# Nine dense tiles for eight, slot sums on VectorE, and other places for the mask gathers in a four-layer graph kernel

## What was changed

Tile 7 becomes dense (`HEAD` 8), so 9 tiles are dense and 23 sparse, with 172 slots a layer. The plan spreads the slot tiles with 3.1 us a step for 4.1, and takes a slot tile 3 steps after its beginning for 4. The sums over the slots are a reduction on VectorE into `sum_s` in SBUF for TensorE products into `ps_e`. In layer 0 GpSimd waits for `node0` (made once all rows are in) only before the first mask gather, and for the first part of the rows before the first gathers. Mask 1 is gathered in layer 0 (after tile 9) and mask 2 at step -6 of layer 1; mask n, from 3 on, is gathered at step 8n - 11, where it was 8n - 7. ScalarE makes mask 0 within its loop of layer 0 and mask 1 just behind it. The two counting helpers follow from ND being odd.

```diff
@@ -80,7 +80,7 @@
         self.steps = seen + count * steps
 
 
-HEAD = 7
+HEAD = 8
 
 
 LAST = 31
@@ -105,7 +105,7 @@
             at = int((1.3 * (issued + k * tiles / len(self.sparse)) + 3.0) / step_us) + 1
             self.start.append(max(at, self.start[-1] + 2 if k else 0))
 
-        ready = [(self.start[k] + 4, t) for k, t in enumerate(self.sparse)]
+        ready = [(self.start[k] + 3, t) for k, t in enumerate(self.sparse)]
         ready += [(8 * n + 20, t) for n, t in enumerate(self.dense)]
         self.order, self.taken, self.finish = [], [], []
         for at, t in sorted(ready, key=lambda r: (r[0], r[1] not in self.dense, r[1])):
@@ -133,7 +133,7 @@
     T = N // P
     CH = N // 512
     Q = N // 1024
-    plan = Plan(T, 4.1)
+    plan = Plan(T, 3.1)
     assert T == 2 * LONGER
     x_rows = x.rearrange("(t p) d -> p t d", p=P)
     out_rows = out.rearrange("(t p) d -> p t d", p=P)
@@ -251,9 +251,10 @@
         weighted = [work[:, 2, i * WIDE * D:(i + 1) * WIDE * D] for i in range(2)]
         dense_rows = [work[:, 0, :], work[:, 1, :]]
         uT_s, hT_s = (work[:, 2, N - (i + 1) * 4 * P:N - i * 4 * P].rearrange("p (f i) -> p f i", i=P) for i in range(2))
-        assert 2 * WIDE * D <= N - 8 * P
+        sum_s = [work[:, 2, N - (9 + i) * P:N - (8 + i) * P] for i in range(2)]
+        assert 2 * WIDE * D <= N - 10 * P
         q_rows = early_max
-        qT = chunk_a[:, :].rearrange("p (n i) -> p n i", i=P)
+        qT = [chunk_a[:, n * P:(n + 1) * P] for n in range(8)] + [queries[:, n, :] for n in range(ND - 8)]
         node0 = sb("node0", [P, T], U32)
         chunk_max = sb("chunk_max", [P, 2, 8])
         negmax_d = sb("negmax_d", [P, 2, 1])
@@ -401,7 +402,6 @@
         delta_used = x_updated
         exp_ready = probs_ready[1]
         r_ready = lhs_ready[3]
-        sums_ready = pv_done[2]
         slot_probs = probs_ready[2]
         slot_scores = rowmax_ready[2]
         mask_made = mask_ready
@@ -410,6 +410,12 @@
 
         def q_count(t):
             return t + 1 + (t + 1) // 4
+
+        def stores_before(n, b):
+            return len([m for m in range(n) if m % 2 == b and m != ND - 1])
+
+        def mask_loads(layer, n):
+            return (layer - 2) * len(range(n % 2, ND, 2)) + n // 2 + 1
 
         def rows_done(layer, f):
             return LONGER + T * (layer - 1) + f + 1
@@ -494,8 +500,8 @@
                     if layer >= 2:
                         for n in range(2):
                             if layer == 2:
-                                sp.wait_ge(mask_stored[0], 16 * (ND // 2 + 1))
-                                sp.wait_ge(mask_stored[1], 16 * (ND // 2 - 1))
+                                for b in range(2):
+                                    sp.wait_ge(mask_stored[b], 16 * stores_before(ND + 1, b))
                                 sp.wait_ge(s_used, CHUNKS)
                             else:
                                 sp.wait_ge(s_ready, CHUNKS * (layer - 1))
@@ -515,7 +521,7 @@
 
                         for n in range(ND):
                             sp.wait_ge(mask_made, n + 1 if n < ND - 1 else ND + 1)
-                            b = n % 2 if n < ND - 1 else 0
+                            b = n % 2 if n < ND - 1 else ND % 2
                             sp.dma_start(mask_rows[n], masks[b]).then_inc(mask_stored[b], 16)
                     else:
                         for n in range(2, ND):
@@ -602,11 +608,12 @@
                                         rows[:, t, :], None).then_inc(rows_scattered, 16)
 
             def sparse():
-                pool.wait_ge(node0_ready, 1)
                 pool.wait_ge(rows_in[0], 16)
 
                 def gather_mask(n):
-                    if n:
+                    if n == 0:
+                        pool.wait_ge(node0_ready, 1)
+                    else:
 
                         pool.wait_ge(mask_made, n)
                     node = bass.IndirectOffsetOnAxis(ap=node0[:, plan.dense[n]:plan.dense[n] + 1], axis=0)
@@ -635,6 +642,8 @@
                         scatter_row(0, t - 3, t - 3)
                     if t == 0:
                         gather_mask(0)
+                    if t == 9:
+                        gather_mask(1)
                 pool.wait_ge(rows_in[2], 16)
 
                 for layer in range(1, LAYERS):
@@ -666,8 +675,10 @@
                         for k in range(NS):
                             if g == (plan.start[k - 3] + 2 if k >= 3 else k - 6):
                                 gather_slots(k)
-                        if layer == 1 and (g + 7) % 8 == 0 and 1 <= (g + 7) // 8 < ND:
-                            gather_mask((g + 7) // 8)
+                        if layer == 1 and g == -6:
+                            gather_mask(2)
+                        if layer == 1 and (g + 11) % 8 == 0 and 3 <= (g + 11) // 8 < ND:
+                            gather_mask((g + 11) // 8)
                         for f in plan.finishes(g - lag):
                             store_row(f)
 
@@ -846,13 +857,13 @@
                             pe.wait_ge(s_used, first + g - 1)
                         part, bank = hT[:, c * 512:(c + 1) * 512], ps_big[:, g % 2, :]
                         if layer == 1:
-                            pe.matmul(bank, qT[:, n, :], part, start=True, stop=True).then_inc(s_ready, 1)
+                            pe.matmul(bank, qT[n], part, start=True, stop=True).then_inc(s_ready, 1)
                             return
                         if layer == 2 and g == 0:
                             pe.wait_ge(rowT_copied, LONGER + ND)
-                        lhs = qT[:, n, :] if layer == 2 else w_a2[:, :]
+                        lhs = qT[n] if layer == 2 else w_a2[:, :]
                         if c == 0:
-                            pe.wait_ge(mask_in[n % 2], 16 * ((layer - 2) * ND // 2 + n // 2 + 1))
+                            pe.wait_ge(mask_in[n % 2], 16 * mask_loads(layer, n))
                         pe.matmul(bank, lhs, part, start=True, stop=False)
                         pe.matmul(bank, ident_b[:, :], masks[n % 2][:, c * 512:(c + 1) * 512], start=False, stop=True)\
                             .then_inc(s_ready, 1)
@@ -883,18 +894,6 @@
                             mm = pe.matmul(ps_acc[:, 0:D], pT[:, g % 2, b * P:(b + 1) * P], hs[:, j, :],
                                            start=(j == 0), stop=(j == T - 1))
                         mm.then_inc(pv_done2, 1)
-
-                    def sum_slots(k):
-
-                        t = plan.sparse[k]
-                        pe.wait_ge(gather_used, LONGER + NS * (layer - 1) + k + 1)
-                        if k:
-
-                            pe.wait_ge(u_ready2, T * (layer - 1) + plan.place[plan.sparse[k - 1]] + 1)
-                        for s in range(plan.slots[t]):
-                            mm = pe.matmul(ps_e[:, 0:D], ident[:, :], weighted[k % 2][:, s * D:(s + 1) * D],
-                                           start=(s == 0), stop=(s == plan.slots[t] - 1))
-                        mm.then_inc(sums_ready, 1)
 
                     def transpose_u(f):
 
@@ -968,8 +967,6 @@
                                 rowT_issued += 1
                             for f in plan.finishes(g - 4):
                                 f_product(f)
-                        for k in plan.begins(g - 3):
-                            sum_slots(k)
 
             pe.wait_ge(flag_ready, 1)
             bad = pe.value_load(bad_flag[0:1, 0:1])
@@ -1081,17 +1078,28 @@
                     act.wait_ge(rowT_ready, t + 1)
                     act.activation(hT_s[:, t % 4, :], ps_t[:, 0:P], ACT.Copy).then_inc(rowT_copied, 1)
                     act.wait_ge(q_ready, q_count(t - 1) + 1)
-                    act.activation(qT[:, t, :] if t < HEAD else q_rows[:, t, :], ps_f[:, 0:P], ACT.Copy).then_inc(q_copied, 1)
+                    act.activation(qT[t] if t < HEAD else q_rows[:, t, :], ps_f[:, 0:P], ACT.Copy).then_inc(q_copied, 1)
                     if t % 4 == 3:
                         other = LONGER + t - 3
                         act.wait_ge(group_ready, t // 4 + 1)
                         act.activation(hT[:, other * P:(other + 4) * P], ps_big[:, 0, :], ACT.Copy).then_inc(group_copied, 1)
                         act.wait_ge(q_ready, q_count(t))
                         if other + 3 == LAST:
-                            act.activation(qT[:, ND - 1, :], ps_big[:, 1, 3 * P:], ACT.Copy)
+                            act.activation(qT[ND - 1], ps_big[:, 1, 3 * P:], ACT.Copy)
                         rest = 3 if other + 3 == LAST else 4
                         act.activation(q_rows[:, other:other + rest, :],
                                        ps_big[:, 1, 0:rest * P].rearrange("p (t d) -> p t d", d=D), ACT.Copy).then_inc(q_copied, 1)
+
+                def make_mask(n):
+
+                    if n < ND:
+                        act.wait_ge(landing_in, 16 * (n + 1))
+                    if n >= 2:
+
```

(41 more changed lines are left out.)

## The computation

```python
h = relu(layernorm(x)); x = x + neighbour_max(h, adj)          # layer 0
h = relu(layernorm(x)); q, k, v = h @ Wq, h @ Wk, h @ Wv       # layer 1
s = q @ k.T - (1 - (adj > 0)) * 1e6
x = x + relu(relu(softmax(s) @ v @ W1 + b1) @ W2 + b2)
h = relu(layernorm(x))                                         # layer 2 (adj is 0 or 1: head 0)
e = leaky_relu((h * W[0]) @ h.T + b[0])
x = x + softmax(where(adj == 1, e, -9e15)) @ h
h = relu(layernorm(x)); g = h @ W                              # layer 3
e = leaky_relu((g @ a1)[:, None] + (g @ a2)[None, :])
x = x + elu(softmax(where(adj > 0, e, -9e15)) @ g)
```

## The kernel as it stood

| | us |
|---|---|
| median of 3 executions (lowest, highest) | 1501.97 (1498.19, 1505.76) |
| the profiled execution: its time, its span | 1506.17, 1504.3 |
| GpSimd (POOL) busy | 1026.6 (68%) |
| VectorE (DVE) busy | 824.9 (55%) |
| TensorE (PE) busy | 741.2 (49%) |
| ScalarE (ACT) busy | 630.8 (42%) |
| first gather of layer 0's sparse part, on the timeline | 439.22 |
| first slot gather of layer 1, on the timeline | 550.23 |

### Profiler output for the unedited kernel

The page is one execution under the profiler, slowest core; times in us unless marked ns, Lnnn a source line. Parts: engine busy times, 40 slices in busy tenths (PEclk is TensorE's granted clock), DMA queues, the critical chain, the costliest instruction groups (busy, mean ns, idle before and its releaser), DMA issues.

```text
span 1504.3 us, 15502 instructions
## 1 busy us (share of the span) xinstructions
PE 741.2 (49%) x4445; PEld 574.2 (38%) x4484; DVE 824.9 (55%) x2559; ACT 630.8 (42%) x1277; POOL 1026.6 (68%) x1034
## 2 busy tenths in 40 slices
PE   0000000000000451767967767887877868879875
PEld 0000000000000230556756653666655736657665
DVE  6698879887423311545755554655655424434433
ACT  4644434420301441335644544555544535544452
POOL 0677777777747645676776737777777577777774
PEclk9999999999999995788988987999998779999998
DMA  9888778741455233443332414222323153233221
GB/s 288 295 298 268 253 247 270 257 140 44 148 173 107 48 104 106 149 130 124 129 131 95 132 31 126 78 78 78 99 56 104 35 133 80 78 79 95 61 51 31
DMA packets 98846, 196.58 MB, mean 131 GB/s; under 512 B 18676, under 2 KB 44280, under 8 KB 94664
## 3 DMA queue, kind: packets, MB, share of 16 engines
q1 hardware_dynamic: 64936, 110.11, 21.5%
q0 software_dynamic: 33824, 85.44, 21.4%
HBM read 170.82 MB, written 24.66 MB: 130 GB/s over the span
## 4 chain that ended last, share of the span: by engine, by line
POOL 46%; issue 19%; DMA 12%; DVE 9%; PE 8%; ACT 5%; POOLq 0%; DVEq 0%; SPq 0%; another core or an unknown queue 0%; ACTq 0%
POOL adj_groups L649 29%; POOL work L591 8%; DMA adj_groups<-in_adj_dram,node 3%; DMA work<-table,early_slots 3%; POOL work L630 3%; PE ps_acc L883 2%; POOL sorted_rows L601 2%; DVE rows L1367 2%; POOL table L619 2%; DMA adj_groups<-table,rows 2%; PE ps_e L895 2%; POOL out_dram L619 1%; ACT adj_groups L1113 1%; DMA rows<-sorted_rows 1%; PE ps_big L871 1%
## 5 line engine op out<-in xcount | busy, mean ns | idle before, releaser
L649 POOL DMA_INDIRECT adj_groups<-table,rows x549 | 564.7, 1029 | 208.4 <-issue 166.8
L591 POOL DMA_INDIRECT work<-table,early_slots x256 | 246.7, 964 | 121.0 <-issue 113.0
L883 PE MATMUL ps_acc<-hs_rows,pT 128*128 128x128 f32 x1536 | 218.7, 288 | 38.1 <-ACT pT L1146 25.7
L883 PEld LDWEIGHTS ps_acc<-hs_rows,pT 128*128 128x128 f32 x1536 | 199.5, 203 | 46.1 <-ACT pT L1146 31.1
L1038 ACT ACTIVATE hT<-adj_groups,minus_half 128x4096 bf16<-128x4096 int32 x32 | 118.7, 3708 | 160.5 <-DMA adj_groups<-in_adj_dram 160.4
L1328 DVE FIND_INDEX8 found_at<-ones,adj_groups 128x8 uint32<-128x520 int32 x256 | 176.8, 692 | 0.0
L1608 DVE CUSTOM_DVE_ANT_0 work<-ps_big,adj_groups 128x512 f32<-128x512 f32 x192 | 131.5, 686 | 70.4 <-ACT adj_groups L1131 50.3
L895 PE MATMUL ps_e<-work,ident 128*128 128x128 f32 x1098 | 142.8, 285 | 8.7 <-DVE rows L1686 8.0
L704 PE MATMUL ps_big<-onehot_b,before_b 128*128 128x400 bf16 x2 | 0.8, 514 | 293.6 <-DVE onehot_b L1396 293.6
L895 PEld LDWEIGHTS ps_e<-work,ident 128*128 128x128 f32 x1098 | 136.1, 201 | 11.4 <-DVE work L1667 9.9
L1146 ACT ACTIVATE pT<-ps_big 128x512 f32<-128x512 f32 x192 | 113.6, 592 | 49.5 <-PE ps_big L871 49.0
(11 more groups left out here) (216 smaller groups left out, 1332.8 us busy)
## 6 DMA issues: line engine op xcount, KB each, us to landing
adj_groups<-in_adj_dram SPq DMA_DIRECT2D x32, 2048.0 KB, 9.4
adj_groups<-mask SPq DMA_DIRECT2D x16, 1024.0 KB, 5.2
adj_groups<-table,rows POOLq DMA_INDIRECT x549
mask<-adj_groups SPq DMA_DIRECT2D x8, 1024.0 KB, 4.2
hs_rows<-table SPq DMA_DIRECT2D x12, 512.0 KB, 5.7
work<-table,early_slots POOLq DMA_INDIRECT x256
rows<-sorted_rows SPq DMA_DIRECT2D x1, 2304.0 KB, 14.5
table<-hs_rows SPq DMA_DIRECT2D x4, 512.0 KB, 6.6
```

The costliest lines, as they stand in the source:

```text
L591: pool.indirect_dma_start(early_rows[:, b, k, :], None, tables[0], bass.IndirectOffsetOnAxis(ap=early_slots[:, b, k:k + 1], axis=0))\
L649: pool.indirect_dma_start(gathered[k % 3][:, s * width:(s + 1) * width], None, tables[layer], bass.IndirectOffsetOnAxis(ap=rows[:, t, s:s ...
L883: mm = pe.matmul(ps_acc[:, 0:D], pT[:, g % 2, b * P:(b + 1) * P], hs[:, j, :], start=(j == 0), stop=(j == T - 1))
```

## A guess before measuring

GpSimd's indirect gathers were taken to bound the attention layers. Savings of 44 (tile 7), 8 (first gathers) and 8 (masks) less 10 (VectorE's sums) gave 50 us, so 1502 - 50 = 1452 us, range 1420 to 1486.

## Timing with the edit

Run time went down by 6.9%.

The changed kernel takes 1397.53 us (median of four; 1395.75 to 1398.41), the kernel before 1500.64 us (median of four): ratio 0.9309, 95% interval 0.9285 to 0.9332. That is 103 us less, twice the forecast, and outside its range (1420 to 1486 us). The profiled execution took 1398.41 us with a span of 1396.6 us; its busy times are GpSimd 998.1 us (71%), VectorE 950.6 (68%), TensorE 678.6 (49%), ScalarE 667.8 (48%). TensorE's mean granted clock is 0.933, where it was 0.924.

A forecast was written before the change was run, and what follows sets the result against it.

The forecast's parts named there:

- Direction and bound: All three attention layers: GpSimd sets the pace, one indirect gather per slot; faster by over 0.5% was given 0.88.
- The gathers of tile 7: Three attention layers: tile 7 becomes dense, so 11 gathers go in each, 33 x 1.33 = 44 us saved.
- The first gathers: Stage before layer 1: the first gathers no longer wait for all rows, which land in 14.5 us; 8 us saved.
- Earlier mask gathers take 8 us of the mask waits away: Layer with the masks: gathering masks earlier saves 8 us of waits, ScalarE's 86.8 us and GpSimd's 36.1 us beforehand.
- the way to become slower: Layers spread over about 98 steps become step-bound at 3.4 us a step, about 1600 us in all; slower given 0.07.
- The feared cost of VectorE's sums: Slot sums on VectorE, 41 us a layer, mostly fill its waits but delay some chunks and buffers; 10 us charged.

## Review

### Why the prediction was wrong in size

**Direction and bound: right.** It said that GpSimd's indirect gathers set the pace of layers 1 to 3. They do: after the change GpSimd issues without a wait from the first slot gather of each layer to its last (the body of the layer), and its gathers still cost 1.03 us and 0.30 us of issue each.

**The gathers of tile 7: right, on a condition that the sum left out.** 33 gathers at 1.33 us were to bring 44 us. With tile 7 made sparse again the kernel took 1447.3 us, 45 us more. But that holds only with the new spread: with the slot tiles planned at 4.1 us a step the ninth dense tile makes the kernel 15 us slower (ratio 0.9763 for 0.9665), as 18 steps of dense work are then left when the last slot tile has begun.

**The first gathers: near.** 8 us were counted for no longer waiting for all rows. The first gather starts at 427.42 us for 439.22, and layer 1's slot gathers start 10.9 us earlier. No kernel changed this part alone, but every kernel that has it starts layer 1 between 537.6 and 539.5 us, whether masks, sums, tile or spread are put back, and the two without it start at 550.2 and 550.7 us.

**The failed step: "Earlier mask gathers take 8 us of the mask waits away".** The prediction had before it ScalarE's 86.8 us of waiting for mask rows and GpSimd's 36.1 us of waiting for a buffer that VectorE had to free. It set them side by side, and gave no working for the 8 us. They are one chain: a mask gather behind 31 slot gathers, ScalarE idle for 32.23 us, slot exponents stuck behind it in ScalarE's list, VectorE waiting 29.63 us for them, GpSimd 13.26 us for VectorE. As the chain closes on the engine that bounds the layer, all 34.4 us of GpSimd's idle time in layer 1's body were to be had, and all went. With only the masks moved the kernel before got 28.5 us faster; with the masks put back the changed kernel lost 41 us.

**A term that was missing: the ends of the layers.** The sum had nothing for the spread, which it named only as the way to become slower. Between a layer's last slot gather and the next layer's first gather GpSimd only scatters rows that come late, 88.8 us in the three layers of before (33.2 + 27.3 + 28.3) and 58.1 us after. The old plan began its last slot tile at step 69 and would have begun it at 66 with nine dense tiles, whose last is due at step 84; the new one begins it at step 86. With the spread put back alone the kernel took 1468.0 us, 68 us more, and the three ends grew to 144.8 us. With eight dense tiles the same spread brings only 9 us. Tile and spread together bring 53 us, of which the prediction had 44.

**The feared cost of VectorE's sums: mis-sized.** Their duration was foreseen (41 us a layer; measured 125.2/3 = 41.7), and 10 us were charged. With the sums back on TensorE (and a slot tile taken 4 steps after its beginning again) the kernel took 1397.8 us against 1397.5: they cost nothing, and bring nothing. Slack took them, but not the slack that was named: the prediction pointed at VectorE's 80.0 us of waits for gathers in layer 2. These are 17.7 us in the changed kernel, and with the sums put back on TensorE they stay at 20.0 us, so other parts of the change had taken most of them. What is shorter with the sums on VectorE is its waiting in layer 2 for ScalarE's dense scores (20.4 us for 46.9) and for TensorE (2.1 us for 25.5). The gathers were not slowed by the sums either: 1033 ns each, 1032 ns with the sums on TensorE. The Trainium skill, "SBUF — State Buffer", section "Who interferes with whom", has it that a `tensor_reduce` never contends with GpSimd on trn2 for the port through which descriptors are written. By that rule the gathers keep their time, and the trace agrees.

**The way to become slower: did not come.** The prediction's rival was that a layer, spread over more steps, becomes bound by the steps; that needed steps that stay near 3.4 us. The plan has 98 steps a layer for 86 (the prediction said 84), and layer 2 lasts 281.4 us, 2.9 us a step, where it was 304.8/86 = 3.5. GpSimd's gathers bound the layer in both kernels, so its length divided by its steps is not what a step costs.

**The main cause.** The kernel is faster because GpSimd, whose gathers bound layers 1 to 3, has 33 fewer of them, no longer stands still in layer 1 for late masks, and waits less for late rows at the ends of the layers. Added one after the other, the parts close, each good to some 4 us. The masks moved alone take 28.5 us off the kernel before (ratio 0.9810). With the first gathers, VectorE's sums and the earlier take of the slot tiles as well, still with eight dense tiles and the old spread, the ratio is 0.9665, 21.8 us more. The ninth dense tile and the new spread bring the last 53.4 us (0.9309), and the sum is 103.7 us (103.1 us by the medians). For these three the prediction had 8 us, 8 - 10 = -2 us and 44 us. It fell short by 20.5 us at the masks and by 9.4 us at tile and spread. The other 23.8 us are 10 us charged for sums that cost nothing, 3 to 4 us by which the first gathers brought more than their 8 (layer 1 starts 10.9 to 12.2 us earlier), and some 10 us that are left open, as no kernel separated them. Of these, 7 us are seen in the three ends of the layers, 82.5 us together for 89.5 with the masks moved alone. The parts depend on one another (the masks are worth 41 us in the changed kernel, the ninth tile 45 us with the new spread and -15 with the old), so in another order they have other sizes.

### What to carry to other kernels

When an engine that takes its instructions in order waits long for one item, look at what stands behind that item in its list, and follow it: if the chain comes back to the engine that bounds the stage, the wait can be worth its full length there: 34.4 us of idle time on the bound engine, 28.5 to 41 us of the kernel's. Issue a transfer that much depends on ahead of a long run of small ones on the same queue. Here GpSimd's track is 0.95 us slices 0.30 us apart while the mask gather waits behind them. The Trainium skill, "Perfetto Trace Analysis", section "What 'DMA-bound' means", reads solid DMA slices on the issuing engine's track as the issue being the bound, and not the moving of the data. By that rule the issue is what binds here, and the trace agrees. And when work moves between a queue-bound and a compute-bound path, plan both to end together: the same ninth dense tile cost 15 us with one plan and brought 45 us with the other.

### What the hardware showed

A reduction on VectorE takes longer where its innermost elements lie apart. These are reductions of the changed kernel from 128 x 512, 1024 and 1280 values (layers 1 to 3): L1669 sums over the slots, with 512 bytes between neighbouring elements, L1645 over the features, side by side.

```profile
L1669 DVE TENSOR_REDUCE work<-work 128x128 f32<-128x1024 f32 x12 | 23.2, 1930 | 0.4
...
L1669 DVE TENSOR_REDUCE work<-work 128x128 f32<-128x1280 f32 x6 | 14.2, 2372 | 0.2
...
L1645 DVE TENSOR_REDUCE score_s<-work 128x8 f32<-128x1024 f32 x8 | 9.7, 1215 | 0.0
...
L1645 DVE TENSOR_REDUCE score_s<-work 128x10 f32<-128x1280 f32 x4 | 5.9, 1482 | 0.0
...
L1669 DVE TENSOR_REDUCE work<-work 128x128 f32<-128x512 f32 x3 | 3.1, 1021 | 0.1
...
L1645 DVE TENSOR_REDUCE score_s<-work 128x4 f32<-128x512 f32 x2 | 1.4, 686 | 0.1
```

1930 ns against 1215 ns, 1.6 times. The outputs differ too (128 columns for 8), but they do not make the difference: L1669 writes 128 columns at every size, and from 512 to 1280 values it still takes (2372 - 1021)/768 = 1.76 ns for each further value, L1645 (1482 - 686)/768 = 1.04 ns. The Trainium skill, "SBUF — State Buffer", in the section "Door 1: The DMA port swizzle", says that accesses within one 16-byte line run at full bandwidth and each that crosses to a new line pays a penalty. The order of the two durations agrees with that.

In the kernel before, a mask gather of 128 rows landed 7.8 to 10.8 us after its issue (median 8.3 us), while its issue took 0.95 us. Where it stood in the queue made the larger difference: issued behind 31 slot gathers it left ScalarE idle for 32.23 us, and issued in layer 0 of the changed kernel the same gather had landed before ScalarE came to make that mask.
